# Weighted rows of two deformable blocks as 32 by 32 matmuls, read straight from the shifted copies of the map

**Trace summary.** The page is one execution under the profiler, slowest core; times in us unless marked ns, Lnnn a source line. Parts: engine busy times, 40 slices in busy tenths (PEclk is TensorE's granted clock), DMA queues, the critical chain, the costliest instruction groups (busy, mean ns, idle before and its releaser), DMA issues.

```text
span 519.2 us, 11541 instructions
## 1 busy us (share of the span) xinstructions
PE 443.9 (85%) x3371; PEld 398.4 (77%) x3371; DVE 435.6 (84%) x719; ACT 407.2 (78%) x546; POOL 281.7 (54%) x191
## 2 busy tenths in 40 slices
PE   1695899999999999999995288999992469999994
PEld 0692799999999999999995046999990116899993
DVE  4798588999889889999896975798999877589897
ACT  5586899999999999999995587877866178887871
POOL 6144566666666665666668300588880000187884
PEclk9997899999999999999998599999995769999997
DMA  5500000000000000000000000000000000000001
GB/s 139 123 3 1 1 2 1 0 0 0 0 0 0 0 0 0 0 0 0 0 0 1 0 0 1 2 0 0 0 1 0 0 2 1 1 1 0 1 0 41
DMA packets 3504, 4.17 MB, mean 8 GB/s; under 512 B 1769, under 2 KB 2732, under 8 KB 3482
## 3 DMA queue, kind: packets, MB, share of 16 engines
q1 hardware_dynamic: 2956, 3.41, 2.4%
q10 hardware_dynamic: 528, 0.52, 0.3%
HBM read 2.36 MB, written 0.52 MB: 6 GB/s over the span
## 4 chain that ended last, share of the span: by engine, by line
PE 77%; DVE 11%; ACT 5%; issue 4%; POOL 1%; DMA 1%; DVEq 0%; ACTq 0%; POOLq 0%
PE PB L1215 29%; PE PB L1321 23%; PE PB L1199 6%; PE PB L1303 5%; PE PB L1230 4%; PE PB L1287 3%; DVE XR L763 3%; PE PB L1222 3%; PE PB L1385 1%; ACT RELMSK L679 1%; PE PB L1168 1%; DVE BST L740 1%; DVE ROWD L968 1%; DMA X<-in_x 1%; DVE HAT L896 1%
## 5 line engine op out<-in xcount | busy, mean ns | idle before, releaser
L1215 PE MATMUL PB<-ARENA,HAT 128*128 x1152 | 181.6, 300 | 0.3 <-issue 0.3
L1215 PEld LDWEIGHTS PB<-ARENA,HAT 128*128 128x128 f32 x1152 | 161.6, 190 | 3.1 <-issue 0.9
L816 DVE TENSOR_TENSOR PROD<-PB,ROWH 128x480 f32<-128x480 f32 x192 | 117.8, 653 | 22.9 <-PE PB L1215 19.8
L1321 PEld LDWEIGHTS PB<-ARENA,HAT 128*128 128x128 f32 x1152 | 128.8, 192 | 3.3 <-issue 3.3
L1321 PE MATMUL PB<-ARENA,HAT 128*128 x1152 | 129.1, 275 | 2.4 <-ACT ARENA L669 2.4
L662 ACT ACTIVATE HAT<-ROWH,PCONST 32x1152 f32<-32x1152 f32 x72 | 90.2, 1253 | 11.0 <-PE PB L1321 10.1
L522 ACT ACTIVATE HAT<-PB 128x512 f32<-128x512 f32 x153 | 85.5, 598 | 12.2 <-PE PB L1199 11.7
L397 POOL TENSOR_TENSOR PROD<-PROD 128x720 f32<-128x720 f32 x32 | 53.8, 1682 | 59.3 <-DVE PROD L816 59.3
L530 ACT ACTIVATE HAT<-HAT,PCONST 128x1024 f32<-128x1024 f32 x66 | 82.9, 1257 | 0.5
L828 DVE TENSOR_REDUCE VAL<-PROD 128x144 f32<-128x1440 f32 x64 | 78.8, 1273 | 4.8 <-DVE PROD L816 1.5
L1199 PE MATMUL PB<-ARENA,SELB 110*128 (+1 forms) x306 | 60.2, 280 | 5.1 <-ACT HAT L522 2.9
(11 more groups left out here) (153 smaller groups left out, 598.6 us busy)
## 6 DMA issues: line engine op xcount, KB each, us to landing
X<-in_x SPq DMA_DIRECT2D x1, 512.0 KB, 3.9
ARENA<-PROD SPq DMA_DIRECT2D x4, 128.0 KB, 2.8
out<-RES SPq DMA_DIRECT2D x1, 512.0 KB, 2.6
ROWD<-in_selb SPq DMA_DIRECT2D x1, 495.0 KB
TOGEN<-in_togen SPq DMA_DIRECT2D x1, 288.0 KB
WR<-in_wr SPq DMA_DIRECT2D x2, 144.0 KB, 2.3
ARENA<-RES ACTq DMA_DIRECT2D x2, 128.0 KB, 3.2
ARENA<-RES SPq DMA_DIRECT2D x2, 128.0 KB, 3.6
```

Source lines behind the costliest of these rows:

```text
L816: ins = nc.vector.tensor_tensor(prod.rearrange("p (m r w) -> p m r w", m=nb, w=w), z.rearrange("p (m r w) -> p m r w", m=nb, w=w), rowh.un ...
L1215: ins = nc.tensor.matmul(o, lhs, rhs, start=True, stop=True)
L1321: ins = nc.tensor.matmul(Z_BANK[j * 2 + k][:, (t - a) * R_COLS:(t - a + 1) * R_COLS].rearrange("p (y o) -> p y o", y=R_WIN), HATR[:, parit ...
```

**Old kernel.**

| what | value |
|---|---|
| median of 3 runs | 521.16 us (521.07 to 522.33) |
| time of the profiled execution | 521.03 us |
| span of its profile | 519.2 us |
| TensorE matmul busy | 443.9 us (85%) |
| VectorE busy | 435.6 us (84%) |
| ScalarE busy | 407.2 us (78%) |
| GpSimd busy | 281.7 us (54%) |
| weighted rows of both blocks, TensorE busy (line 1303) | 33.5 us, 128 instructions |

**Task.**

```python
x = x + _L0_conv_ref(_gn(x), ...)   # block 1: modulated deformable convolution
x = x + _L1_conv_ref(_gn(x), ...)   # block 2: offsets and mask by a 3x3 convolution, deformable 3x3
x = x + _L2_conv_ref(_gn(x), ...)   # block 3: plain 3x3 convolution
x = x + _L3_conv_ref(_gn(x), ...)   # block 4: as block 2, without the mask

# block 2, with _bilinear_gather sampling x at float positions (0 outside)
wi = conv_general_dilated(x, offset_w, window_strides=(1, 1), padding='SAME', ...) + offset_b
o1, o2, m = jnp.split(wi, 3, axis=1)
mask = jax.nn.sigmoid(m)
samp = _bilinear_gather(x, y, xs)            # y, xs: pixel + tap + o1, o2
out = einsum('bckhw,ock->bohw', samp * mask[:, None], deform_w.reshape(CO, C, 9)) + deform_b
```

**Modification.**

`XNB` and its memset go. `XR` gets rows of 34 columns instead of 32, in which each copy holds whole rows at its own shift, so that copy `q` has the unshifted row at columns `2 - q` to `2 - q + 31`. The weighted row `y` is now four matmuls, one per image, with 32 channels of copy `y % 3` as contraction and 32 pixels as output partitions. Rows 0 to 3 are issued between the two halves of the convolution. VectorE's list of rows grows from 10 to 14, and the places of the row copies in both engines' programs change.

```diff
-DVE_ROWS = [y for y in range(H) if y % 4 == 0 or (y % 4 == 2 and y < 8)]
+DVE_ROWS = [y for y in range(0, H, 2) if y not in (14, 30)]
-        XR = sb("XR", [KC, B, H + 2, W])
-        SHIFTS = ((1, W, 0), (0, W, 0), (0, W - 1, 1))
+        XR = sb("XR", [KC, B, H + 2, W + 2])
...
-            nc.gpsimd.memset(XR[:, :, 1:H + 1, 0:W:W - 1], 0.0).then_inc(border_zero, 1)
+            for x in (0, W):
+                nc.gpsimd.memset(XR[:, :, 1:H + 1, x:x + 2], 0.0).then_inc(border_zero, 1)
...
-            nc.gpsimd.memset(XNB, 0.0).then_inc(xnb_zero, 1)
...
# ScalarE, shifted_copies
-                            XR[C:2 * C, b, dst_rows, :], map[part, :]...
+                            XR[C:2 * C, b, dst_rows, 1:W + 1], map[part, :]...
# ScalarE, row_layer
                 offsets(0)
-                act.wait_ge(xnb_zero, 1)
-                act.wait_ge(copy_act, 2 * n)
-                for b in range(XNB_ACT):
-                    part = slice(b * C, (b + 1) * C)
-                    nc.scalar.copy(XNB[part, :, b * W:(b + 1) * W],
-                                   XR[C:2 * C, b, 1:H + 1, :]).then_inc(s["xnb_ready"], 1)
+                weighted_row(1)
+                weighted_row(3)
                 offsets(1)
...
-                weighted_row(1)
+                weighted_row(5)
                 block(0, 0)
-                weighted_row(3)
+                weighted_row(7)
                 block(0, 1)
-                weighted_row(5)
-                weighted_row(7)
+                weighted_row(9)
+                weighted_row(11)
                 block(0, 2)
-                weighted_row(9)
-                weighted_row(10)
-                weighted_row(11)
+                weighted_row(13)
+                weighted_row(14)
                 block(0, 3).then_inc(s["hat_done"], 1)
...
-                for y in ACT_ROWS[7:]:
+                for y in ACT_ROWS[8:]:
# VectorE, normalise
-                            x0, x1, sx = SHIFTS[kx]
                             ins = nc.vector.tensor_scalar(
-                                XR[kx * C:(kx + 1) * C, b, dst_rows, x0:x1], maps[part, src_rows, sx:sx + x1 - x0],
+                                XR[kx * C:(kx + 1) * C, b, dst_rows, 2 - kx:2 - kx + W], maps[part, src_rows, :],
# VectorE, row_layer
-                dve.wait_ge(xnb_zero, 1)
-                dve.wait_ge(copy_act, 2 * n)
-                for b in range(XNB_ACT, B):
-                    part = slice(b * C, (b + 1) * C)
-                    nc.vector.tensor_copy(XNB[part, :, b * W:(b + 1) * W],
-                                          XR[C:2 * C, b, 1:H + 1, :]).then_inc(s["xnb_ready"], 1)
+                weighted_rows(0, 4)
                 turn(0)
+                weighted_rows(4, 8)
                 dve.wait_ge(s["ox_ready"], 2)
                 nc.vector.transpose(POS[:, 16:H, :]...).then_inc(s["pos_ready"], 1)
-                weighted_rows(0, 2)
                 turn(1)
...
-                weighted_rows(2, 4)
+                weighted_rows(8, 10)
...
-                weighted_rows(4, 8)
+                weighted_rows(10, 12)
                 reach_flag(s)
-                weighted_rows(8, 16)
+                weighted_rows(12, 16)
# TensorE
-            def conv(n, done):
+            def conv(n, done, between=None):
                 for j in range(2):
+                    if j == 1 and between:
+                        between()
...
-                                XR[:, b, 16 * j + ky:16 * j + ky + 16, :], start=(ky == 0), stop=(ky == K - 1))
+                                XR[:, b, 16 * j + ky:16 * j + ky + 16, 1:W + 1], start=(ky == 0), stop=(ky == K - 1))
...
-                        nc.tensor.matmul(Z_BANK[y % 4][:, 0:R_TERMS], XNB[:, y, :], weights[:, :],
-                                         start=True, stop=True).then_inc(s["fc_mm"], 1)
-                conv(convw, s["ox_mm"])
-                pe.wait_ge(s["xnb_ready"], B)
-                weighted_rows(0, 8)
+                        q = y % K
+                        copy = slice(q * C, (q + 1) * C)
+                        for b in range(B):
+                            ins = nc.tensor.matmul(Z_BANK[y % 4][b * W:(b + 1) * W, 0:R_TERMS],
+                                                   XR[copy, b, y + 1, 2 - q:2 - q + W], weights[copy, :],
+                                                   start=True, stop=True)
+                        ins.then_inc(s["fc_mm"], 1)
+                conv(convw, s["ox_mm"], lambda: weighted_rows(0, 4))
+                weighted_rows(4, 12)
                 flag(s)
-                weighted_rows(8, 16)
+                weighted_rows(12, 16)
                 flag_everywhere(s)
...
                 weighted_rows(16, H)
```

More of the change, by code:

```diff
@@ L40 @@
 KC = K * C
-XNB_ACT = 3
 VC = HALVES * TAPS * 16
@@ L151, in build @@
         MSK = RELMSK[:, n_rel:2 * n_rel]
-        XNB = RELMSK[:, 0:H * P].rearrange("p (y m) -> p y m", y=H)
         ROWD = sb("ROWD", [P, STEP * NREL * WIN])
@@ L256, in build @@
                   "half_sum", "val_ready", "t_ready", "vt_done", "w_ready", "y_done", "y_zero", "res_mm", "x_done", "x_added")
-        names_r = ("xnb_ready", "fc_mm", "fc_act", "fc_dve", "ox_mm", "ox_ready", "pos_first", "pos_ready", "msk_ready",
+        names_r = ("fc_mm", "fc_act", "fc_dve", "ox_mm", "ox_ready", "pos_first", "pos_ready", "msk_ready",
                    "far_ready", "far_t", "flag_ready", "flag_b", "px_ready", "px_turned",
@@ L264, in build @@
         S1, S3 = ({n: sem(f"{layer}_{n}") for n in names_r} for layer in ("l1", "l3"))
-        xnb_zero, fc_zero, hat_zero = sem("xnb_zero"), sem("fc_zero"), sem("hat_zero")
+        fc_zero, hat_zero = sem("fc_zero"), sem("hat_zero")
         XT_BANK = [PB[n] for n in (0, 1, 6, 7)]
@@ L489, in shifted_copies @@
                 act.wait_ge(gn_scale, n)
-                act.wait_ge(border_zero, 2)
+                act.wait_ge(border_zero, 3)
                 for h in range(2):
@@ L496, in shifted_copies @@
                         ins = nc.scalar.activation(
-                            XR[C:2 * C, b, dst_rows, :], map[part, :].rearrange("p (a b) -> p a b", a=H)[:, src_rows, :],
+                            XR[C:2 * C, b, dst_rows, 1:W + 1], map[part, :].rearrange("p (a b) -> p a b", a=H)[:, src_rows, :],
                             ACT.Identity, bias=SHIFT[part, :], scale=RSTD[part, :])
@@ L754, in normalise @@
                                                ALU.mult).then_inc(gn_scale, 1)
-                dve.wait_ge(border_zero, 2)
+                dve.wait_ge(border_zero, 3)
                 for h in range(2):
@@ L1405, in _ @@
             pe.wait_ge(ld_w1, 192)
-            pe.wait_ge(border_zero, 2)
+            pe.wait_ge(border_zero, 3)
             row_layer(S1, 1, 0, WR[0])
```

**Estimate beforehand.** The prediction took the change to act between a block's normalisation and its first products: 2.5 (memset) + 0.8 + 0.8 (each block's row chain) - 0.3 (wider copies) = 3.8 us less, so 517.3 us, range 513.0 to 520.0.

**After the run.** New time over old: 1.026, so slower.

The changed kernel took 536.48 us (median of 4 runs, 531.63 to 540.76) against 521.16 us before: a ratio of 1.026, 95% interval 1.017 to 1.035, so it is slower, by 1.7 to 3.5%. The ratio leaves out the slowest of the four runs; the other three took 531.63, 533.91 and 539.05 us. The profiled execution took 533.91 us, with a span of 532.1 us (before 519.2), 12.9 us more.

A forecast was written before the change was run, and what follows sets the result against it.

The forecast's parts named there:

- the last term of the sum: Shifted copies in three layers: 3% wider, they were to cost 0.3 us in all.
- a row on TensorE I take as unchanged: Weighted rows on TensorE: 0.50 us a row before, from 7.56 us for 30 passes, and about the same after.
- the 0.48 that the forecast worked out from the convolution: New weighted row: 288 columns at the rate of the convolution's second half, 24 of 512 columns in 2.5 us.
- the place of rows 0 to 3: Between the convolution's halves: 2.0 us of rows plus 2.5 us second half, so the second bias comes 0.6 us later.
- the store's memset: GpSimd's 3.52 us memset in block 2 goes, so GpSimd ends before the copies begin: 2.5 us less, block 2 alone.
- the stores: Three ScalarE stores of the map, 3.18 us ahead of the second bias, go in both blocks; less than that is won.
- The strongest way to a slower kernel: Small matmuls overlap only in twos or run at half clock: 1 us a row, about 540 us; chance of slower 0.12.

**Why the prediction was wrong.**

The forecast was 517.3 us, 3.8 us less; measured were 536.48, 15.3 more. The main cause is that the change moved two engines into a slower state in work that it doesn't mention: VectorE's shifted copies in three layers, 0.83 us a copy instead of 0.56, and TensorE, whose granted clock fell to 0.50 around the new matmuls. With the copies cut at row 18 instead of 17 the changed kernel took 530.85 us, and with rows 0 to 3 behind the convolution besides, 524.78; the products then still took 4.7 us more than before, as they began at the low clock.

The step that failed first is the last term of the sum, "the copies, 3% wider, cost 0.3 us over three layers". The new copies read whole map rows, 17 or 15 of 32 columns, which lie one behind the other in the source, and write them at a pitch of 34. A copy of 544 elements took 0.83 us, where 527 elements had taken 0.56, and one of 480 took 0.76, where 465 had taken 0.53; eight of each stand in each of three layers, 4.0 us more a layer. The layout alone, in the kernel before, made it 9.9 us slower (530.95 us); with the halves cut at row 18 instead of 17 and nothing else changed, the same kernel took 522.06, the time before within its interval. So 8.9 us hung on an odd number of rows there. In the changed kernel the same cut was worth less, 3.1 us against the profiled run (533.91 us) and 5.6 by the medians, to 530.85 us: in the profiled runs, behind the quicker copies, the rows and the second half of block 2's convolution fell to the low clock, and took 2.07 and 5.13 us instead of 1.17 and 2.78. The page VectorE: DVE Perf Modes of the Trainium skill, section "Mode 2×_2P — use both read ports for one tensor", states for the mode in which an instruction with one source in SBUF gives two results a cycle that the outermost dimension has to be even, or odd and equal for source and destination. The traces agree if whole rows that touch in the source count as one run: 17 rows of 31 in both (the copies before) were fast, a run of 544 against 17 rows slow, and 18 rows fast at 0.57 us for 576 elements. That they are taken as one run is inferred from this, and not shown by itself.

The second step is that "a row on TensorE I take as unchanged", with a convolution half at 2.5 us in front of it, which left the clock out. At a given clock the new row was better than forecast: 0.29 us at the full clock, 0.52 at half, against 0.50 before (the 0.48 that the forecast worked out from the convolution comes out at 0.47). But it wasn't run at the full clock. With the 128x128 matmuls and the layout cut evenly the granted clock was 1.00 in the row stage of block 2 from 308 to 323 us; with nothing but the form of the matmuls changed it was 0.51 in that stretch, and it stayed low into the products behind, whose 540 instructions of a block went from 60.55 to 62.8 us. That form alone cost 4.9 us (522.06 to 526.91), 4.6 of them in the products.

The third is the place of rows 0 to 3. They were booked at 2.0 us between the halves of the convolution in both blocks, and the second half behind them at 2.5 us, which it had taken in block 2 of the kernel before; in block 4 it had taken 3.1. In block 2 of the changed kernel they had the full clock and took 1.17 and 2.78 us, but in block 4 they took 2.07 and 5.07, at 0.50 and 0.52. The first half in front of them ran at 0.50 there in the kernel before as well; then, the second half had followed at once and the clock had risen in it (0.90 from 424 to 428 us). With the rows put behind the convolution, and the copies cut evenly, the kernel took 524.78 us, 6.1 less than with them between.

What was right: the store's memset was in the way of the first copy of block 2. With evenly cut copies, that copy took 0.48 us without the memset, and 2.11 and 2.83 in two kernels that kept it. In the changed kernel its 0.74 us shows nothing of this, as the slow copies took the same with the memset in place. The way from the first copy to the products is shorter without the stores, too, but not in the order that the forecast had booked: with evenly cut copies and rows 0 to 3 between the halves it was 0.4 us longer in block 2 and 2.9 in block 4. With these rows behind the convolution it was 2.6 us shorter in block 2 and 0.5 in block 4, about 3.1 us where 4.1 had been booked. The strongest way to a slower kernel, rows of 1 us at half clock or in pairs and a time of about 540 us, named the clock, and its time lies near the measured one by luck: rows at half clock took 0.52 us, not 1; the cost was in the copies, the convolution and the products.

The runs form a ladder from before to after: 521.2 before; 522.1 with the new layout, cut evenly; 526.9 with the small matmuls; 524.8 without the store and its memset and with the rows shared out anew; 530.9 with rows 0 to 3 between the halves; 536.5 with the odd cut. The last step is the least sure in size, as the changed kernel's runs spread over 9 us; and a step of 1 or 2 us is unsure in any case, as block 2 began at 287.50 us in one and at 289.18 in the other of two kernels that are the same up to there. It is shown that the low clock in the row stages and at the start of the products comes with the form of the matmuls, as nothing else was changed in that step; what about the form keeps the clock low stays open. That the products behind small matmuls would come back to 60.55 us if the clock were held up isn't shown: with full-size matmuls added among the rows, the clock stayed at 0.50 and the kernel took 576.62 us.

**What to carry to other kernels.**

When a layout changes, price every instruction that touches the tile again by its own access pattern, also in stages the change isn't about: here a copy lost its fast rate through one odd count of rows, and an even cut gave it back at no cost. When a matmul is cut into smaller tiles, read the granted clock in that stretch and in the full-size matmuls behind it, and try the small ones behind large ones and not between them: that order alone was worth 6.1 us here. A gain on a critical stretch is worth checking against what runs after it: in the best order tried, 3.1 us were won ahead of the products, and 4.7 lost in them.

**What the runs showed of the hardware.**

- VectorE's copies of whole, touching map rows in float32, written at a pitch of 34, cost about 1.05 ns an element beyond a fixed part with 17 or 15 rows (830 to 763 ns for 64 elements fewer), and about 0.52 with 18 or 14 (570 to 504 ns for 128 fewer).
- The slow copies have a good side: while GpSimd's memsets ran until 289.80 us, the first slow copy, begun at 287.50, took 0.74 us, where a first fast one took 3.08 us in the kernel before and 2.11 with the even layout alone, in both to 0.3 us past the end of the last memset.
- Four 32x32 matmuls a row, on row groups that change from row to row, overlapped beyond the row: 1.17 us for four rows at the full clock, 2.07 at half. With 128x128 bfloat16 matmuls between them, a row took 1.11 us at half clock. The page TensorEngine Tiling (Array Packing) of the Trainium skill states in its section "Tiling Modes" that different tiles work in parallel and that a change of the tiling mode drains TensorE; these numbers agree with both, though no run separates the change of mode from that of the type.
- The granted clock stood at 0.50 through 42 us of these rows and 128x128 bfloat16 matmuls, in which TensorE was busy for 41.1 us; with the full-size float32 products behind the changed kernel's rows it rose to 1.00 some 7 us after their start.
